# Spreading the gates of a mixture of experts by two 64-row matmuls instead of two 128-row ones

### Which function is being tuned?

```python
def _moe(tokens, router_w, w1, b1, w2, b2):
    N = tokens.shape[0]
    E = router_w.shape[0]
    logits = tokens.astype(jnp.float32) @ router_w.astype(jnp.float32).T
    probs = jax.nn.softmax(logits, axis=-1)
    rw, re = jax.lax.top_k(probs, TOP_K)
    ...
    combine = jnp.zeros((N, E), tokens.dtype).at[jnp.arange(N)[:, None], re].set(rw)
    out = tokens
    for e in range(E):
        h = jax.nn.gelu(tokens @ w1[e] + b1[e], approximate=False)
        y = h @ w2[e] + b2[e]
        out = out + combine[:, e:e + 1] * y
    return out
```

### What was edited?

The matmul of half h now reads rows 64h to 64h + 63 of `selector` and `ct_s` alone. The 24 non-zero rows of half h of `selector` lie 64h rows lower than before, at the second copy of the weights for h = 1. The number of matmuls, their columns, where they write and their place in the order are as before.

```diff
             for h in range(H):
                 for p in range(PARTS):
                     r = CP * h + E * p
-                    sp.dma_start(sel_f[r + p:r + p + E, :], k_sel[r:r + E, :]).then_inc(s_const, 16)
+                    at_r = 64 * h + r + p
+                    sp.dma_start(sel_f[at_r:at_r + E, :], k_sel[r:r + E, :]).then_inc(s_const, 16)
...
                 wait(pe, s_gm, u)
                 for h in range(H):
-                    last = t.matmul(p01[:, h, 0:CH], selector[:, (4 * h + j) * 128:(4 * h + j + 1) * 128],
-                                    ct_s[:, c, :], start=True, stop=True)
+                    r = slice(64 * h, 64 * h + 64)
+                    last = t.matmul(p01[:, h, 0:CH], selector[r, (4 * h + j) * 128:(4 * h + j + 1) * 128],
+                                    ct_s[r, c, :], start=True, stop=True)
                 last.then_inc(s_c, 1)
```

### What did one profiled run look like?

One profiled execution on the slowest core, in us unless ns is written; L12 is line 12 of the kernel. 1 busy time (PEld: TensorE's weight loads), 2 busy tenths in 40 slices (PEclk: granted clock), 3 DMA queues, 4 the chain that ended last, 5 costly groups with the idle time before them and its releaser, 6 DMA issues. The chain is left out here.

```text
span 1105.5 us, 25729 instructions
## 1 busy us (share of the span) xinstructions
PE 1036.0 (94%) x9158; PEld 713.7 (65%) x9158; DVE 912.7 (83%) x2575; ACT 551.0 (50%) x917; POOL 148.3 (13%) x179
## 2 busy tenths in 40 slices
PE   7948999999999999999699999999999999999997
PEld 7926777777777777777555555555555555555554
DVE  6943888888888788887789899899889989988885
ACT  0014555565665456553355555555555555555553
POOL 7021233232232222232100000000000000000000
PEclk9966999999999799996599999999999999999999
DMA  9603555555555446544112222222222222222221
GB/s 284 247 9 84 135 133 141 141 125 143 134 141 143 119 118 151 138 120 119 51 42 71 72 70 73 67 71 72 75 67 69 74 68 75 68 70 73 75 72 47
DMA packets 244773, 111.89 MB, mean 101 GB/s; under 512 B 199392, under 2 KB 242656, under 8 KB 243888
## 3 DMA queue, kind: packets, MB, share of 16 engines
q1 hardware_dynamic: 235456, 96.91, 35.4%
q10 hardware_dynamic: 8064, 12.85, 3.4%
q0 software_dynamic: 1136, 0.56, 0.2%
HBM read 71.60 MB, written 38.67 MB: 100 GB/s over the span
## 5 line engine op out<-in xcount | busy, mean ns | idle before, releaser
L587 ACT ACTIVATE arena<-p,b_s 128x896 f32<-128x896 f32 x224 | 212.4, 996 | 15.3 <-PE p L1115 13.0
L891 DVE TENSOR_TENSOR arena<-arena,p 128x896 f32<-128x896 f32 x150 | 162.4, 1083 | 27.7 <-ACT arena L587 17.1
L1115 PE MATMUL p<-thl,w_hi 128*128 128x448 f32 x448 | 146.9, 409 | 0.4 <-DVE thl L863 0.4
L1140 PE MATMUL p<-arena,w_s 128*64 128x448 f32 x600 | 133.7, 545 | 0.3 <-DVE arena L891 0.3
L1125 PE MATMUL p<-arena,selector 128*128 128x448 bf16 x448 | 124.8, 360 | 6.5 <-DVE arena L891 2.9
L1115 PE MATMUL p<-thl,w_lo 128*128 128x448 f32 x448 | 128.0, 367 | 0.0
L600 ACT ACTIVATE thl<-arena 64x896 fp32r<-64x896 f32 x56 | 53.3, 952 | 103.8 <-DMA arena<-tn_spill 103.8
L1115 PEld LDWEIGHTS p<-thl,w_hi 128*128 128x128 f32 x448 | 85.5, 191 | 14.3 <-issue 0.8
L480 POOL TENSOR_TENSOR yb<-yb,bet 128x448 f32<-128x448 f32 x56 | 59.2, 1057 | 259.0 <-DVE xn_s L829 259.0
L594 ACT ACTIVATE arena<-arena 64x448 bf16<-64x448 bf16 x56 | 32.3, 576 | 118.7 <-DVE arena L859 118.6
L891 DVE TENSOR_TENSOR sq<-arena,p 128x896 f32<-128x896 f32 x74 | 80.1, 1082 | 13.6 <-ACT arena L587 9.6
(11 more groups left out here) (180 smaller groups left out, 1813.9 us busy)
## 6 DMA issues: line engine op xcount, KB each, us to landing
tn_spill<-tnt_s ACTq DMA_DIRECT2D x56, 224.0 KB, 2.7
arena<-tn_spill SPq DMA_DIRECT2D x56, 224.0 KB, 3.4
t_s<-tn_spill SPq DMA_DIRECT2D x56, 224.0 KB, 2.5
arena<-in_x_dram SPq DMA_DIRECT2D x112, 96.0 KB, 2.6
xn_rows<-xn_s SPq DMA_DIRECT2D x56, 192.0 KB, 2.1
out_dram<-arena SPq DMA_DIRECT2D x112, 96.0 KB, 1.8
resid<-in_x_dram SPq DMA_DIRECT2D x6, 1568.0 KB, 14.4
v_a<-xn_rows SPq DMA_DIRECT2D x56, 168.0 KB, 3.4
```

The costliest lines, as they stand in the source:

```text
L587: a.activation(hid[:, j % 2, :].rearrange("p (h n) -> p h n", h=H), (p34 if j % 2 == 0 else p56)[:, :, 0:CH], ACT.Gelu, bias=b1_s[:, j:j + ...
L891: v.tensor_tensor(gated[u % 3].rearrange("p (h n) -> p h n", h=H), hid[:, j % 2, :].rearrange("p (h n) -> p h n", h=H), p01[:, :, 0:CH], A ...
L1115: last = t.matmul(bank[:, h, 0:CH], w[:, 128 * j:128 * (j + 1)], thl[:, c, h, :], start=(k == 0), stop=(k == 1))
L1140: last = t.matmul(p2[64 * h:64 * h + 64, 0:CH], w2_s[:, j, :], gated[u % 3][:, h * CH:(h + 1) * CH], start=False, stop=(j == 3))
```

### How fast was the old version?

| | before |
|---|---|
| time, median of 3 runs | 1103.78 us (1103.2 to 1103.79) |
| profiled execution: time, span | 1107.27 us, 1105.5 us |
| busy in the span: PE, DVE, ACT | 1036.0 (94%), 912.7 (83%), 551.0 us (50%) |
| L1125, the spreads, x448 | 124.8 us busy, 360 ns mean of one |
| L1125, weight loads, x448 | 25.7 us busy, 98 ns mean of one |
| L891, the gates, x150 and x74 | 162.4 and 80.1 us busy |

### Did it help?

Run time went down by 1.0%.

| | before | after |
|---|---|---|
| time, median of 18 runs | 1105.0 us (1100.62 to 1117.45) | 1095.87 us (1086.82 to 1112.53) |
| ratio after / before | | 0.990, 95% interval 0.9872 to 0.9929 |
| profiled execution: time, span | 1107.27, 1105.5 us | 1109.48, 1107.6 us |
| busy in the span: PE, DVE | 1036.0, 912.7 us | 1029.6, 908.7 us |
| spreads, busy, mean of one | 124.8 us, 360 ns | 81.9 us, 362 ns |

A forecast was written before the change was run, and what follows sets the result against it. TensorE's order was taken to pace the last stage, with VectorE close behind and limiting once TensorE got shorter. An average 0.22 us over 56 chunks gave 12 us, so 1103.8 - 12 = 1091.5 us, range 1079 to 1105.

The forecast's parts named there:

- The two matmuls of a spread overlap: Last stage, four spreads a chunk: two 64-row matmuls run together, saving 0.75 us per chunk, 42 us if TensorE alone counted.
- The sign that it rested on: First stages' paired 64-row score matmuls: 28 instructions took 1.34 us, against an estimated 1.49 us one after another.
- Changes of shape: Last stage: three new tile-shape changes per chunk expose weight loads, two ahead of larger f32 loads, costing about 0.35 us together.
- TensorE nets 0.4 us: Last stage: TensorE's saving less the exposed weight loads is 0.4 us per chunk, 22 us.
- VectorE limits what is left: Last stage: after TensorE's saving VectorE limits, working without a gap from gate 0 to the end of gate 2.
- Chunks with a long routing step: Last-stage chunks holding a routing step of 0.56 us on VectorE: little to gain.
- the others, about half: Last-stage chunks with shorter routing steps, about half of them: can give 0.3 to 0.4 us.
- The mean: Average gain over the last stage's 56 chunks: 0.22 us each, 12 us.
- The way to be slower: Last stage: halves don't overlap, only three exposed loads are added, 56 x 0.2 = 11 us, 1115 us; slower had chance 0.15.

### Why was the prediction right, and where its sizes were off?

The cause of the gain: the two 64-row matmuls of a spread run at the same time, so a spread takes 0.29 us of TensorE's order instead of 0.48, and that counts at the two of a chunk's four spreads that have second layers behind them. With only those two in halves, the last stage (first gate to last) took 539.0 us, as with the full change, against 547.2 us before; with only the other two it took 546.1 us. With both matmuls of each spread on the same 64 rows, where a pair took 0.55 us instead of 0.36, it took 565.7 us. The forecast was 1091.5 us from 1103.8; measured were 1095.87 against 1105.0 (medians).

- **The two matmuls of a spread overlap, which saves 0.19 us a spread.** Right. The spreads' busy time fell from 124.8 to 81.9 us while one matmul stayed at 360 ns. The sign that it rested on, 64-row score matmuls that took 1.34 us where 1.49 was reckoned for one after another, was weak: 10% of overlap at most, and the 1.49 counts 64 f32 columns as twice 64 bf16 ones, for which no row was given. That the spreads overlap in full was a good guess and no reading. The page "TensorE: Matmul & The Clock Gate" of the Trainium skill says, under Why this matters for your kernels, that a matmul over 32 rows takes the same time as one over 128 and that the gain is that tiles run at once. The runs agree for 64 rows: on the same 64 rows the pair stayed at 0.55 us, on two halves it took 0.36.
- **Changes of shape give 0.35 us a chunk back, and TensorE nets 0.4 us.** The kind was right, the loss too small. The exposed loads measured 0.09 us ahead of spread 0 (0.49 us from the last first-layer matmul instead of 0.40) and 0.19 to 0.20 us behind each of spreads 1 and 3 (0.81 us from the spread to the second group of first-layer matmuls, as before), 0.48 to 0.5 us in all. TensorE's net was 9.63 - 9.38 = 0.25 us a chunk (the distance of chunks where TensorE alone limits), which is 13 to 14 us over the stage where 22 had been counted.
- **VectorE limits what is left.** Right. With four VectorE operations (about 1.0 us a chunk) left out of both kernels, the change took 12.8 us off the last stage; with them it took 8.2. So VectorE's chain took 4.6 us of TensorE's gain. It does so at spread 3, which waits for gate 2: it starts within 0.07 us of that gate's end in 42 of 56 chunks before and 44 after, but in 4 and 7 with the four operations left out.
- **Chunks with a long routing step (a VectorE operation of 0.56 us) win little, the others, about half, 0.3 to 0.4 us.** The first part was right: from gate 0 to the end of gate 2 VectorE works for 7.02 us in both kernels, from there to the next gate 0 it is 2.72 us before and 2.64 after, and those chunks went from 9.73 to 9.64 us. The second was too high on both counts: the others won 0.25 us, since TensorE gave no more, and they were 12 of the 42 undisturbed ones, not about half. The mean was 8.2 / 55 = 0.15 us a chunk, not 0.22: 8 us in the last stage, not 12. The whole kernel's ratio of 0.990 (0.987 to 0.993) is 11 us, 8 to 14 by its interval; it holds both 8.2 and 12, so the traces, not the times, show this shortfall.
- **The way to be slower: no overlap, 11 us more.** It didn't happen, and it was priced too low: it charged 0.2 us a chunk for the same three loads that the sum for the gain had put at 0.35 us, which would have been 20 us. Measured were 18.5 us more in the last stage, 0.45 us a chunk, with both matmuls on the same rows.

Why chunks with a long routing step won anything at all: their gate 0 waits for spread 0, and not for the GELU to which the profile puts some of these waits down. In 47 of the 50 chunks from the sixth to the 55th, gate 0 begins 0.09 us after the end of spread 0 in the kernel before and 0.10 us after it in the changed one, always the same, while the GELU has been done for 0.24 and 0.15 us. In two of the other three it is the GELU that ends last, and gate 0 follows it by 0.03 us. Spread 0 starts 0.09 us later in the chain and is 0.19 us shorter, which gives these chunks 0.09 us. Had spread 0 ended another 0.12 us earlier, the GELU would have limited (an estimate: 0.15 - 0.03).

### What carries over to other kernels?

Two matmuls over at most 64 useful rows can run at once if each has its own half of the rows (here each also wrote its own bank), but ask for each what stands next to it. Here the whole saving of 0.19 us was kept between neighbours that already differed in shape (128x64), about half of it behind a 128x128 matmul (0.09 us lost), and none of it ahead of a 128x128 f32 weight load (0.19 to 0.20 us lost). Here two of four spreads held the whole gain. And measure the engine behind: VectorE was 90% busy and took 4.6 of the 12.8 us that TensorE would have given.

### What did the hardware show beyond what was expected?

- The f32 weight load behind a 64-row spread cost 0.19 to 0.20 us, as much as the overlap had saved, to within 0.01 us; the bf16 load ahead of one cost 0.09 us behind a 128-row matmul. Behind the 32-column matmuls that transpose the weights there was no more wait than with 128 rows: 0.14 us from their start to spread 3 with 64 rows (1004.83 to 1004.97), 0.13 us with 128 (1045.79 to 1045.92, where only j = 0 and 2 were in halves).
- The stages ahead of the change, with the same code, moved the start of the last stage between 543.4 and 560.5 us in the profiled executions. Between the two kernels' traces the granted clock there accounts for most of it: 0.86 against 1.00 from 450 to 500 us, for example, and in all 114 us at 1.2 GHz ahead of the first gate against 97 us, an estimated (114 - 97) / 2 = 8.5 of the 10.4 us. The 10.4 us are as large as the whole effect of the change; within the last stage, at full clock, undisturbed chunks of one kind agree to 0.07 us.
